# 54 zero products on TensorE in front of nine opening steps of a decoder layer

**Profile.** How to read it: one execution, slowest core, us unless ns; L and a number is a source line. 1 busy time by engine, 2 the same in 40 slices (tenths; PEclk the granted TensorE clock), 3 DMA queues, 4 the chain that set the end, 5 groups by cost and what they waited for, 6 DMA issues and landing times.

```text
span 389.9 us, 5452 instructions
## 1 busy us (share of the span) xinstructions
PE 320.5 (82%) x1699; PEld 193.9 (50%) x1711; DVE 228.5 (59%) x653; ACT 145.0 (37%) x290; POOL 135.8 (35%) x170
## 2 busy tenths in 40 slices
PE   2848659799999799884987889747999888899995
PEld 1323335343565244542434524225887766688883
DVE  5773385752597613981359771115664399976662
ACT  2403304426651456332632055314545421323221
POOL 7240022002300511542004048501555674565662
PEclk9885577889999789996998689958999999999999
DMA  3302700440015196163201001532102520452000
GB/s 99 91 13 83 170 2 0 105 95 20 3 40 125 53 268 106 35 111 75 55 0 54 3 19 49 155 82 55 43 21 89 171 81 2 136 149 70 0 0 27
DMA packets 31401, 26.85 MB, mean 69 GB/s; under 512 B 5857, under 2 KB 28067, under 8 KB 31158
## 3 DMA queue, kind: packets, MB, share of 16 engines
q1 hardware_dynamic: 30125, 24.40, 25.2%
q0 software_dynamic: 1248, 2.11, 1.7%
HBM read 19.53 MB, written 7.23 MB: 69 GB/s over the span
## 4 chain that ended last, share of the span: by engine, by line
PE 50%; DVE 23%; DMA 8%; issue 7%; POOL 7%; ACT 3%; SPq 1%; POOLq 0%; DVEq 0%; ACTq 0%
DVE nmax_mask L1248 7%; PE pC L1663 3%; PE pC L1660 3%; PE pS L1437 3%; PE pA L1587 3%; PE pS L328 3%; PE pS L1440 3%; POOL sort_scr L744 3%; PE pS L329 2%; PE pS L330 2%; PE pS L1616 2%; PE pS L1495 2%; PE pS L1619 2%; DMA q_stack<-mT 2%; PE pB L1587 2%
## 5 line engine op out<-in xcount | busy, mean ns | idle before, releaser
L1248 DVE TENSOR_REDUCE nmax_mask<-pS 128x3 f32<-128x462 f32 (+1 forms) x96 | 52.5, 576 | 16.4 <-PE pS L1619 15.6
L897 ACT ACTIVATE prob<-pS 128x512 f32<-128x512 f32 x80 | 44.0, 596 | 25.7 <-PE pS L1440 13.6
L1616 PE MATMUL pS<-k_stack,q_stack 72*128 72x154 bf16 x256 | 36.1, 246 | 3.5 <-DMA q_stack<-q_scr 3.4
L1619 PE MATMUL pS<-mbias,ident_bf 128*128 128x462 bf16 (+1 forms) x96 | 35.7, 372 | 0.0
L782 POOL TENSOR_TENSOR sortT_lo<-late,sortT_hi 128x512 fp32r<-128x512 f32 x22 | 28.6, 1302 | 20.4 <-ACT sortT_hi L957 20.3
L1616 PEld LDWEIGHTS pS<-k_stack,q_stack 72*128 72x128 bf16 x256 | 21.8, 106 | 16.5 <-issue 10.3
L761 POOL DMA_INDIRECT out_scr<-expert_y,meta x23 | 22.6, 983 | 19.9 <-ACT expert_y L946 13.7
L1437 PE MATMUL pS<-q_stack,k_stack 75*128 75x512 bf16 (+1 forms) x64 | 25.8, 402 | 2.4 <-ACT prob L897 1.2
L957 ACT CAST sortT_hi<-late 128x512 fp32r<-128x512 f32 x22 | 13.6, 620 | 36.1 <-DVE late L1300 36.1
L787 POOL TENSOR_SCALAR att_veps<-att_mv 128x4 f32<-128x4 f32 x4 | 0.9, 227 | 69.2 <-DVE att_mv L1188 69.2
L1269 DVE RECIPROCAL rz<-pG 128x16 f32<-128x16 f32 x16 | 4.1, 255 | 32.7 <-PE pG L1412 32.6
(11 more groups left out here) (347 smaller groups left out, 766.2 us busy)
## 6 DMA issues: line engine op xcount, KB each, us to landing
prob<-w_scr SPq DMA_DIRECT2D x16, 256.0 KB, 3.5
q_stack<-q_scr SPq DMA_DIRECT2D x9, 384.0 KB
q_scr<-q_parts SPq DMA_DIRECT2D x12, 128.0 KB, 2.3
k_stack<-k_scr SPq DMA_DIRECT2D x36, 40.0 KB
sort_scr<-blank SPq DMA_DIRECT2D x5, 258.0 KB, 8.8
q_stack<-sort_scr SPq DMA_DIRECT2D x5, 258.0 KB, 2.8
res<-in_x_dram SPq DMA_DIRECT2D x4, 256.0 KB, 5.0
wgp_raw<-in_L_ffn_wg_dram SPq DMA_DIRECT2D x1, 1024.0 KB, 8.2
```

What stands on the lines that cost most here:

```text
L897: act.activation(prob[:, (NSB * b + n) % NBUF, :], score_bank(b, NSA + n)[:, :], ACT.Exp).then_inc(s_exp, 1)
L1248: dve.tensor_reduce(nmax[:, qt, hs[0]:hs[-1] + 1], score_bank(b, n)[:, 0:len(hs) * KEYS].rearrange("p (h k) -> p h k", k=KEYS), AX.X, ALU. ...
L1616: pe.matmul(dst[:, i * KEYS:(i + 1) * KEYS], q_stack[b % 2][0:STACK, h, qt * P:(qt + 1) * P], k_stack[b % 2][0:STACK, h, 0:KEYS], start=(i ...
L1619: pe.matmul(dst[:, 0:len(hs) * KEYS].rearrange("p (h k) -> p h k", k=KEYS), ident_bf[:, :], mbias[:, qt, :].unsqueeze(1).broadcast_to([P, ...
```

**Old kernel.**

| What | Value |
|---|---|
| Time, median of 3 runs | 390.57 us (389.51 to 391.53) |
| The profiled execution | 391.63 us, its span 389.9 us |
| TensorE busy, share of the span | 320.5 us, 82% |
| VectorE busy | 228.5 us, 59% |
| Chain that ended last, by engine | PE 50%, DVE 23%, DMA 8%, issue 7%, POOL 7%, ACT 3% |
| Granted TensorE clock, mean of the span | 0.897 |

**Computes.**

```python
x = x + mix(layernorm(x))          # silu(x @ Win + bin); h = 0.9 h + xt * Bp; y = h . Cp + Dp * xt; y @ Wout + bout
x = x + xattn(layernorm(x), ctx)   # 16 heads of 8, 154 keys, masked softmax, Wq Wk Wv Wo
x = x + experts(layernorm(x))      # router, 3 Sinkhorn rounds, top 2 of 8 experts, relu(x wg) * (x wp) @ wo
```

**Modification.** A tile of zeros, `warm_rows` (128 x 512 bfloat16), is set by VectorE at its start. TensorE waits for it and for the bfloat16 identity before its first step. In front of nine steps it then runs 2 to 14 products of the identity with the zeros, 54 in all, each 512 columns wide. All write bank `pS1`, which nothing reads until row 0's second unit of `scores_max` starts it anew. None of them waits for anything or releases anything.

```diff
+        warm_rows = sb("warm_rows", [P, S], BF16)
...
+        WARM = {("setup_mix", 0, 0): 8, ("win", 0, 0): 2, ("mix_product", 0, 0): 6, ("mix_T", 0, 0): 3,
+                ("norm_T", 0, "att"): 14, ("q_product", 0, 0): 2, ("norm_T", 1, "mix"): 4, ("win", 1, 0): 2,
+                ("scores_max", 0, 0): 13}
...
+            dve.memset(warm_rows[:, :], 0.0)
             dve.memset(mbias_rem[:, :, :, :], 0.0).then_inc(s_seg, 1)
...
+            def keep_warm(step, b, n):
+
+                for _ in range(WARM.get((step, b, n), 0)):
+                    pe.matmul(pS1[:, :], ident_bf[:, :], warm_rows[:, :], start=True, stop=True,
+                              skip_group_check=True)
...
+            pe.wait_ge(s_identb, 1)
+            pe.wait_ge(s_seg, 1)
             for step, b, n in STEPS:
+                keep_warm(step, b, n)
```

**Forecast.** The prediction took the opening as a serial chain until the queries land at about 42.6 us, TensorE mostly at half clock. Savings of 1.9, 1.7, 0.5 and 0.9 to 1.0 made 5.0 us, plus 0.3: 385.3 us, range 382.0 to 388.8.

**Outcome.** Run time went down by 1.3%.

The change takes 383.55 us (median of four runs, 382.48 to 387.07) beside 390.04 us of the kernel before (388.27 to 391.53): a ratio of 0.9869, 95% interval 0.9823 to 0.9914. It is faster by 6.5 us. Measured again later with ten runs, beside thirteen of the kernel before, it took 385.71 us against 389.44: 0.9891, 0.9848 to 0.9933, or 3.7 us. The prediction was 385.3 us.

The account below looks back on a forecast made before the run.

Parts of the forecast that it names:

- The first eight fillers fit ahead of the first transposes: Kernel start: the eight fillers begin when the identity is ready and fit before the first transposes, even at half clock.
- Row 0's two `win` products save 1.9 us: Opening, row 0: the two products, 3.8 us from first start to last end, take about 1.9 at full clock.
- The two mix products save 1.7 us: Opening, row 0: the two mix products, half of them at the low clock, save about 1.7 us at full clock.
- The query transposes save 0.5 us: Opening, row 0: the query transposes, 1.16 us, save 0.5 us once TensorE stays at full clock.
- The query product saves 0.9 to 1.0 us: Opening, row 0: the query product, 2.08 us at half clock, saves 0.9 to 1.0 us at full clock.
- The sum of these, 5.0 us: Savings on row 0's `win`, mix products, query transposes and query product, all on the chain to the first scores: 5.0 us.
- The strongest way to slower: Fourteen fillers at half clock take 6.0 us in a 4.18 us wait, others overrun too: about 392.5 us; slower's chance 0.08.
- Row 1's `win` and mix products add 0.3 us: Beside the queries' DRAM trip: 1 to 2 us possible, but the wait outgrows thirteen fillers and clock may fall; counted 0.3.
- The later steps simply move forward: After the opening: no work removed, steps move forward; the clock's later dips may move a microsecond or two either way.

**Why the time was right and the sum was not.**

**Main cause.** The fillers keep TensorE at full clock through most waits of the opening. The mean granted clock from 16 to 50 us rose from 0.65 to 0.90, and to 0.95 in a second trace of the change. Row 0's query product took 1.12 or 1.13 us in all five traces with fillers ahead of it, and 2.07 or 2.08 in the three without. The first scores start at 40.3 and 40.2 us where they started at 42.75; at row 2's mix transposes, behind all fillers, the lead is 2.9 and 3.6 us. A kernel with fillers in one later wait alone gives a second execution of the opening without any: there the first scores start at 42.43 us, and the lead over it at row 2's mix transposes is 1.9 and 2.5 us. Fillers at four of the nine places alone, those in front of row 0's mix and query steps, brought the first scores to 39.98 us and the time to 386.9 us, 3.3 us under before.

When 31 fillers stood before the query transposes in place of 14, the time went back to 389.6 us, with a ratio of 0.9985 to before. So more fillers than the wait holds cost the gain. That they do it by way of the opening is not shown: the one profiled execution of that kernel, at 388.05 us, had the first scores at 41.78 us and still led by 3.3 us at row 2's mix transposes.

**What was measured beyond that lead.** The change gained 6.5 us in its first four runs and 3.7 us in ten later ones, beside a kernel before that moved by 0.6. The first four (382.5 to 387.1 us) lie within the spread of the ten (381.7 to 387.4), so the two figures differ by no more than the executions do. The lead behind the opening is about the second figure, or somewhat less beside the second execution without fillers.

In the first two profiled executions the spans differ by 7.5 us, and the rest of that stands in places that no filler touches. One is a 2.5 us wait near 131 us: in the kernel before the clock fell in it, in the first trace of the change it did not, in the second it did, with the same wait for the same producer. Fillers in that wait alone made the stretch behind it 2.8 us shorter; added to the change they brought 383.1 us against 385.7. Another is a 5.3 us wait for the fetched row maxima, 2.0 to 2.7 us in all seven other traces, one with an opening without fillers among them.

The Trainium skill's page "TensorE: Matmul & The Clock Gate", Part 1, The HAM clock gate, says that the array's clock is halved or released by a monitor of how busy the engine has been, and that the window it goes by runs free and is not reset when a kernel starts. The traces agree with the two levels: read in half microseconds, the granted clock is 0.50 or 1.00 but where it changes. That the same wait of 2.5 us ended at one level or the other fits a window that runs free, but no run here tests it.

**Step by step.**

- The first eight fillers fit ahead of the first transposes: right. They took 3.38 us from 2.48 us, nearly all at half clock, and the first transposes start at 6.32.
- Row 0's two `win` products save 1.9 us: wrong, and this is the step that cost the most. They took 1.97 and 1.91 us (2.08 and 1.92 before). Two fillers just ahead of them ran in 0.60 us, at full clock, but the granted clock fell at about 9 us, when the first product had just begun. Moreover the price was wrong even at full clock: in the run with 31 fillers `win` took 1.13 and 1.02 us and ended 1.85 us earlier, and the mix product began 0.59 us earlier, because VectorE was scaling weights until about 12 us and only then took up the activation. The forecast had read the chain at half clock, in which VectorE's work was hidden behind `win`.
- The two mix products save 1.7 us: nearly. From the start of the first to the end of the second it was 5.5 us and is 3.9. The transposes behind them start 1.34 us earlier; the scan waited a microsecond for VectorE, which was busy with row 1's layer norm until about 18.5 us.
- The query transposes save 0.5 us: only 0.15 (1.16 to 1.01 us). They take four pieces from VectorE one after the other, and these set their pace.
- The query product saves 0.9 to 1.0 us: right, 2.08 to 1.13.
- The sum of these, 5.0 us: 2.4 measured at the first scores.
- The strongest way to slower, fourteen fillers at half clock that take 6.0 us: it did not come. They took 3.19 us, at full clock, as the forecast had them if the clock held.
- Row 1's `win` and mix products add 0.3 us, as the wait for the queries grows past its thirteen fillers and the clock may fall there: its `win` ran at full clock (1.13 and 1.02 us), but the wait for the fetched queries stayed at 2.8 us behind the thirteen fillers and the clock fell in it; the first mix product, at 41.06 us, took 3.62 us (3.02 in the second trace). With the change and the fillers in the later wait, the same product took 1.88 us behind a wait of 3.4 us, so the clock does not fall there in every execution. Up to row 2's mix transposes the lead still grew by 0.5 and 1.0 us in the two traces of the change, so the fall was foreseen and the size a little small.
- The later steps simply move forward, with a microsecond or two either way: near it over ten executions (3.7 us at the end for a lead of 2.9 to 3.6), but not in one, as a single later fall of the clock is worth 2.8 us.

The forecast of 385.3 us lies beside 383.55 and 385.71, but partly by luck. Two errors offset each other: 2.6 us too much in the first 43 us, and only 0.3 for what lies behind. And as a gain it was 5.3 us, where the first runs gave 6.5 and the ten later ones 3.7; that 385.71 is so near owes 1.1 us to a kernel before that stood at 389.44 and no longer at 390.57.

**What stays open.** Fillers at the other five places alone gave 386.6 us, 3.6 us under before, though the first scores were only 0.55 us earlier and the lead at row 1's mix transposes only 1.0 us, of which 0.3 and 0.8 came in an opening with no filler at all. So a gain came without the lead that the main cause goes by. Its ten executions spread over 11 us. The one that was profiled led by 2.6 us at row 2's mix transposes, with a shorter fall of the clock between, as one of the two traces of the change has it too; one trace does not say whether row 1's fillers or chance spared it. The run with 31 fillers leaves a doubt the other way round: its profiled execution had the lead, and the median of its ten is that of before. So the two halves cannot simply be added up, and how much of the gain falls to row 1's fillers was not settled.

**What to carry to other kernels.**

Where a serial opening leaves TensorE idle for a few microseconds at a time, count each product of it at both clock levels, and then look for what else in the chain would end last at the higher level; here VectorE took back 1.3 of 1.85 us. Products of zeros with no wait of their own, fewer than the wait holds, can keep the clock up (from 0.65 to 0.90 and 0.95 here); more than the wait holds cost the whole gain (389.6 us). Before a difference between two traces is explained, look whether the same fall of the clock or the same long wait is there in a second trace of the same program or of a near relative: here 5.9 of the 8.7 us at 192 us were not (2.8 for the clock near 131 us, 3.1 for the fetched maxima).

**What was not expected of the hardware.**

One and the same program has the clock at either level in the same step from execution to execution: row 0's first `win` product, with the same fillers ahead of it, took 1.13 to 2.08 us in five traces, 1.97 and 1.67 in the two of the change. In the wait of 2.5 us near 131 us the clock fell before the transposes in four of the six traces in which nothing filled it. In series of nine runs and more the times of one program spread by 4 to 11 us (the kernel before: 385.5 to 392.1 in 24 runs), more than the opening gains. That the clock makes the spread is likely but not shown: of the ten later runs of the change the slowest, 387.42 us, had a mean granted clock of 0.916 and the fastest, 381.72, 0.940.
